# Two-layer gated block with routed experts: the additions of combined groups dealt out beside the tiles, the zeros of the spare rows written at the last turn

## The edit

Three things are moved. The zeros behind the experts' places are issued in `load_experts`, ahead of the experts' weights, and no longer behind the last turn. The eight additions of a group, made in one block after a pair of tiles, are dealt out two beside each of four tiles; they begin one pair of tiles later. The transfers are moved to match: a group's base load and its gathers begin one tile later, and the finished group is stored eight tiles after the place at which its own loads were due, ahead of the base load of the group two behind it, which waits for that store.

```diff
@@ -546,6 +546,11 @@
                     sp.dma_start(base_rows[i - 1], x_out[:, :, :]).then_inc(base_stored.sem, 16)
 
             def load_experts():
+                for h in range(HALVES):
+                    spare = slot_rows[h * REGION + E * CAP:(h + 1) * REGION, :]
+                    sp.dma_start(spare.rearrange("(n p) d -> p n d", p=P),
+                                 zeros[:, :].bitcast(I32).unsqueeze(1).to_broadcast([P, 2 * E, D]))\
+                        .then_inc(spare_filled, 16)
                 sp.wait_ge(st_ready[1].sem, st_ready[1].at(groups - 1, UNITS - 1))
                 for t in range(KT):
                     sp.dma_start(experts_in[t], a["ew1"][t * P:(t + 1) * P, :]).then_inc(w_loaded[2], 16)
@@ -556,11 +561,6 @@
                         .then_inc(w_loaded[3], 16)
 
             turns(run_turn, sp.Fori, load_experts)
-            for h in range(HALVES):
-                spare = slot_rows[h * REGION + E * CAP:(h + 1) * REGION, :]
-                sp.dma_start(spare.rearrange("(n p) d -> p n d", p=P),
-                             zeros[:, :].bitcast(I32).unsqueeze(1).to_broadcast([P, 2 * E, D])).then_inc(spare_filled, 16)
-
             def store_tile(i):
                 sp.wait_ge(r_out.sem, r_out.at(i, 0))
                 sp.dma_start(yg[i // half_tiles][i % half_tiles], r_y[i % 2]).then_inc(r_stored[i % 2].sem, 16)
@@ -581,14 +581,15 @@
 
             for i in range(half_tiles, tiles):
                 g, part = divmod(i - half_tiles - COMBINE_AT, COMBINE_EVERY)
-                if part == 0 and 0 <= g < half_groups:
-                    if g:
-                        store_out(g - 1)
+                if part == 0 and 2 <= g < half_groups + 2:
+                    store_out(g - 2)
+                if part == 1 and 0 <= g < half_groups:
                     if g == 0:
                         sp.wait_ge(base_stored.sem, base_stored.before(groups + 1))
                     load_base(g)
                 store_tile(i)
-            store_out(half_groups - 1)
+            for g in range((half_tiles - 1 - COMBINE_AT) // COMBINE_EVERY - 1, half_groups):
+                store_out(g)
             for i in range(half_groups, groups):
                 load_base(i)
                 if i > half_groups:
@@ -783,7 +784,7 @@
             per_tile = 2 * SEQS // COMBINE_EVERY
             for i in range(half_tiles, tiles):
                 load_rows(i)
-                g, part = divmod(i - half_tiles - COMBINE_AT, COMBINE_EVERY)
+                g, part = divmod(i - half_tiles - COMBINE_AT - 1, COMBINE_EVERY)
                 if 0 <= g < half_groups:
                     if g == 0 and part == 0:
                         pool.wait_ge(tables_made[0], 2)
@@ -1802,20 +1803,24 @@
             rows_low(3, 1)
             hidden_low(2, 0)
             expert_out(1, 0, 1)
-            def combine(i, k):
+            def combine(i, part, parts):
+
                 par, ih = i % 2, i // 2
-                if k == 0:
-                    dve.wait_ge(b_loaded[par].sem, b_loaded[par].at(ih, "base"))
-                    dve.wait_ge(y_loaded[par].sem, y_loaded[par].at(ih, 2 * SEQS - 1))
-                else:
-                    dve.wait_ge(combined_first.sem, combined_first.at(i, 0))
-                for s in range(SEQS):
-                    c = k * SEQS + s
+                per = 2 * SEQS // parts
+                for c in range(part * per, (part + 1) * per):
+                    k, s = divmod(c, SEQS)
+                    if s == 0:
+                        if k == 0:
+                            dve.wait_ge(b_loaded[par].sem, b_loaded[par].at(ih, "base"))
+                            dve.wait_ge(y_loaded[par].sem, y_loaded[par].at(ih, 2 * SEQS - 1))
+                        else:
+                            dve.wait_ge(combined_first.sem, combined_first.at(i, 0))
                     n = i * 2 * SEQS + c
                     ins = dve.scalar_tensor_tensor(out=c_base[par][:, s, :], in0=c_y[par][:, c, :],
                                                    scalar=gate_of[:, n:n + 1], in1=c_base[par][:, s, :],
                                                    op0=ALU.mult, op1=ALU.add)
-                ins.then_inc((combined if k else combined_first).by(0), 1)
+                    if s == SEQS - 1:
+                        ins.then_inc((combined if k else combined_first).by(0), 1)
 
             def two_tiles(ih):
                 rows_low(ih * 2, 0)
@@ -1842,19 +1847,26 @@
             if 2 + TABLE_TILES < half_tiles // 2:
                 with dve.Fori(2 + TABLE_TILES, half_tiles // 2) as ih:
                     two_tiles(ih)
+            def combine_beside(t):
+
+                g, part = divmod(t - half_tiles - COMBINE_AT - COMBINE_EVERY, COMBINE_EVERY)
+                if 0 <= g < half_groups:
+                    combine(g, part, COMBINE_EVERY)
+
             for ih in range(half_tiles // 2, tiles // 2):
-                two_tiles(ih)
-
-                g, part = divmod(2 * ih - half_tiles - COMBINE_AT, COMBINE_EVERY)
-                if part == COMBINE_EVERY - 2 and 0 <= g < half_groups:
-                    combine(g, 0)
-                    combine(g, 1)
+                rows_low(ih * 2, 0)
+                hidden_low(ih * 2 - 1, 1)
+                expert_out(ih * 2 - 2, ih - 1, 0)
+                combine_beside(ih * 2)
+                rows_low(ih * 2 + 1, 1)
+                hidden_low(ih * 2, 0)
+                expert_out(ih * 2 - 1, ih - 1, 1)
+                combine_beside(ih * 2 + 1)
             hidden_low(tiles - 1, 1)
             expert_out(tiles - 2, tiles // 2 - 1, 0)
             expert_out(tiles - 1, tiles // 2 - 1, 1)
             for i in range(half_groups, groups):
-                combine(i, 0)
-                combine(i, 1)
+                combine(i, 0, 1)
 
 
 def kernel(**inputs):
```

## The computation

```python
def _L1_ffn_ref(x, router_w, router_bias, sw1, sw3, sw2, ew1, ew2):
    N_EXPERTS, TOP_K = 8, 2
    xf = x.reshape(-1, C)
    shared_out = jax.nn.silu(xf @ sw1) * (xf @ sw3) @ sw2
    s = jax.nn.sigmoid((xf @ router_w.T).astype(jnp.float32))
    _, topk_idx = jax.lax.top_k(s + router_bias, TOP_K)
    ...
    comb = jnp.einsum('nke,nk->ne', one_hot, gates)
    h = jax.nn.gelu(jnp.einsum('nd,edh->neh', xf, ew1), approximate=False)
    y = jnp.einsum('neh,ehd->ned', h, ew2)
    routed_out = jnp.einsum('ned,ne->nd', y, comb)
    return (shared_out + routed_out).reshape(B, T, C)

x = x + jnp.tanh(g_xattn[0]) * _L0_xattn_ref(_layernorm(x), ctx_1024, ctx_1024, mask)
x = x + jnp.tanh(g_ffn[0]) * _L0_ffn_ref(_layernorm(x), ...)
x = x + jnp.tanh(g_xattn[1]) * _L1_xattn_ref(_layernorm(x), ctx_1024, ...)
x = x + jnp.tanh(g_ffn[1]) * _L1_ffn_ref(_layernorm(x), ...)
```

## Baseline

| What | Value |
|---|---|
| time, median of 3 runs | 4289.99 us (4284.78 to 4290.77) |
| the profiled execution: its own time, its span | 4292.15 us, 4290.3 us |
| busy in the span: PE, DVE, ACT, POOL | 3535.7, 2908.6, 2416.9, 2571.4 us |
| 3420 to 3500 us (last turn): PE, DVE, ACT, POOL busy of 80 us | 49.08, 46.44, 29.98, 53.54 us |
| 3500 to 3600 us (end of the turns, first tiles): the same of 100 us | 64.66, 55.02, 39.39, 33.51 us |
| 3700 to 3800 us (tiles of the first half) | 93.13, 56.49, 51.41, 26.87 us |
| 3900 to 4000 us (tiles of the second half, with combining) | 81.34, 66.68, 43.79, 73.53 us |
| 4150 to 4200 us (the other groups combined), of 50 us | 0.00, 16.14, 0.00, 37.96 us |

### Profiler output for the unedited kernel

One profiled execution on the slowest core, in us unless ns is written; L12 is line 12 of the kernel. 1 busy time (PEld: TensorE's weight loads), 2 busy tenths in 40 slices (PEclk: granted clock), 3 DMA queues, 4 the chain that ended last, 5 costly groups with the idle time before them and its releaser, 6 DMA issues.

```text
span 4290.3 us, 116724 instructions
## 1 busy us (share of the span) xinstructions
PE 3535.7 (82%) x40304; PEld 2591.1 (60%) x40305; DVE 2908.6 (68%) x8203; ACT 2416.9 (56%) x4313; POOL 2571.4 (60%) x3001
## 2 busy tenths in 40 slices
PE   3888989989989988899888888888889758988820
PEld 2566666666666666666666666666666536766620
DVE  4577777777777777777777777777777656556643
ACT  3566666666666666666666666666666434544410
POOL 5466666666666666666666666666666564247756
PEclk9899999999999999999999999999999879999965
DMA  3433333333333333333333333333333134457755
GB/s 97 110 89 88 88 88 89 88 88 89 92 89 93 91 90 88 88 88 89 89 89 89 89 89 89 89 89 89 89 93 81 50 127 144 147 180 249 253 186 191
DMA packets 275358, 462.35 MB, mean 108 GB/s; under 512 B 38262, under 2 KB 130188, under 8 KB 274572
## 3 DMA queue, kind: packets, MB, share of 16 engines
q1 hardware_dynamic: 237196, 345.98, 28.7%
q0 software_dynamic: 37632, 109.10, 8.6%
HBM read 255.72 MB, written 180.36 MB: 102 GB/s over the span
## 4 chain that ended last, share of the span: by engine, by line
POOL 32%; issue 31%; PE 17%; DVE 9%; DMA 5%; ACT 4%; SPq 1%; POOLq 1%; ACTq 0%; DVEq 0%
POOL prob L681 16%; PE ps L1149 4%; PE ps L1163 3%; PE ps L910 3%; POOL key_stack L768 3%; POOL slot_rows L702 3%; DMA query_stack<-queries_laid_out 2%; POOL hid L694 2%; POOL key_rows L715 1%; POOL rstd L671 1%; PE ps L1136 1%; DMA queries_laid_out<-Q_l 1%; ACT xn L1231 1%; DVE negmax L1477 1%; PE ps L900 1%
## 5 line engine op out<-in xcount | busy, mean ns | idle before, releaser
L681 POOL TENSOR_TENSOR prob<-prob 128x512 f16<-128x512 f32 x1024 | 1208.8, 1189 | 170.8 <-ACT prob L1217 168.3
L1477 DVE TENSOR_REDUCE negmax<-ps 128x4 bf16<-128x512 f32 x1024 | 701.3, 685 | 618.8 <-PE ps L849 614.1
L1215 ACT ACTIVATE prob<-ps,lnP 128x512 f32<-128x512 f32 x1024 | 702.1, 686 | 232.4 <-PE ps L879 231.0
L1217 ACT ACTIVATE prob<-ps,lnP 128x512 f16<-128x512 f32 x1024 | 706.6, 690 | 0.0
L900 PE MATMUL ps<-V_h,prob 128*128 128x17 f16 x8192 | 468.5, 172 | 43.0 <-DVE mT L1482 32.0
L900 PEld LDWEIGHTS ps<-V_h,prob 128*128 128x128 f16 x8192 | 417.4, 97 | 112.8 <-issue 38.1
L849 PE MATMUL ps<-key_stack,query_stack 128*128 128x128 f16 x4096 | 410.8, 225 | 25.1 <-DMA query_stack<-queries_laid_out 13.0
L876 PE MATMUL ps<-mT,pick 128*128 128x128 bf16 x4096 | 412.4, 225 | 14.6 <-ACT prob L1217 13.8
L900 PE MATMUL ps<-V_l,prob 128*128 128x17 f16 x4096 | 408.9, 171 | 0.0
L879 PE MATMUL ps<-query_stack,key_stack 128*128 128x256 f16 x2048 | 407.1, 282 | 0.0
L689 POOL TENSOR_TENSOR x_after_c<-att,x_after_b 128x256 f32<-128x256 f32 x128 | 93.0, 726 | 486.5 <-DVE att L1465 486.5
(11 more groups left out here) (281 smaller groups left out, 9381.8 us busy)
## 6 DMA issues: line engine op xcount, KB each, us to landing
query_stack<-queries_laid_out SPq DMA_DIRECT2D x384, 128.0 KB, 4.1
key_stack<-keys_laid_out SPq DMA_DIRECT2D x192, 256.0 KB, 3.9
ydram<-x_ln SPq DMA_DIRECT2D x144, 256.0 KB
x_ln<-in_x SPq DMA_DIRECT2D x32, 512.0 KB, 3.7
ctx_in<-in_ctx SPq DMA_DIRECT2D x32, 512.0 KB, 3.6
queries_laid_out<-Q_h SPq DMA_DIRECT2D x64, 256.0 KB, 2.1
queries_laid_out<-Q_l SPq DMA_DIRECT2D x64, 256.0 KB, 2.4
x_in<-in_x SPq DMA_DIRECT2D x32, 512.0 KB, 5.4
```

The costliest lines, as they stand in the source:

```text
L681: pool.tensor_tensor(PL[:, v % 4, :], P32[:, v % 4, :], PH[:, v % 4, :], ALU.subtract)\
L1215: act.activation(P32[:, v % 4, :], src, ACT.Exp, bias=lnP[:, :], scale=scale)\
L1217: act.activation(PH[:, v % 4, :], src, ACT.Exp, bias=lnP[:, :], scale=scale)\
L1477: dve.tensor_reduce(negmax[:, k % 2, 4 * r:4 * r + 4], ps[:, SQ, :].rearrange("p (c k) -> p c k", c=4), AX, ALU.max, negate=True).then_inc ...
```

## A guess before measuring

GpSimd's wait for the zeros bounds the tiles' start; a chain through base load and VectorE's additions bounds the combining groups, then a buffer loop. 4290 - 16 - 4 = 4270 us, range 4251 to 4282; faster by over 0.2% 0.87.

## Measured

New time over old: 0.9983, so close to no change.

| | before | after |
|---|---|---|
| time, median of 20 runs each | 4288.73 us (4284.42 to 4296.53) | 4281.35 us (4273.7 to 4290.69) |
| ratio, 95% interval | 1 | 0.9983 (0.9976 to 0.999) |
| profiled execution: time, span | 4292.15, 4290.3 us | 4286.37, 4284.6 us |

The kernel became faster by 7.4 us, 0.17% (0.10 to 0.24% by the interval), where 20 us were forecast. The two traces are compared at a few marks; every time is from the start of the span.

A forecast was written before the change was run, and what follows sets the result against it.

The forecast's parts named there:

- The zeros: Start of the expert tiles: issued one turn earlier, they end GpSimd's 16.3 us wait, leaving the last scatter binding; -16 us.
- The combining tiles: Second half's tiles, where 16 groups are combined: dealing out the additions removes their block; 0 to -8 us, likeliest -4.
- a loop through the two buffers of gathered rows: Combining tiles: a group's first gather waits for the last addition of two groups before, with row loads behind it; 16.5 us.
- the base load's wait for a store: Combining tiles: the base load starts later, behind the store of the group two before; no separate size given.
- the way from the gather's release to the next turn: Combining tiles: four gathers and two row loads, 7.3 us, then 3.6 us for the rows and 0.6 us for the turn.
- the length of the loop: Combining tiles: time from one turn through last addition, gathers and row loads to the next turn, 16.5 us.
- The other part of the loop: Combining tiles: turn to last addition, two matmul runs of 1.48 us, copy, additions and gaps; about 5 us, an estimate.
- The sum: Combining tiles: about 5 us, 7.3 us, 3.6 us and 0.6 us added up to a loop of 16.5 us.
- The block of additions: Combining tiles before the change: eight additions on VectorE, in a chain with the 6.9 us base load; 16.8 us a group.
- The floor by GpSimd's twelve issues: Combining tiles: eight gathers at 1.3 us, four row loads at 1.2 us, 15.2 us a group; reaching it gives 24 us.
- The way by which it could fail: Combining tiles: 5 us row loads make the loop 18 us, 14 groups lose 17 us; with late weights, 4293 us.
- Late weights: Expert tiles: weights queued behind the 4 MB of zeros come a little late, part of the no-gain case ending at 4293 us.

## Looking back

### Why the prediction was half right

The main cause of the outcome: moving the zeros gained 13.6 us (measured alone: 4274.66 us against 4288.27 us), and dealing out the additions lost 5 to 7 us of it (alone: 4293.43 us; beside the zeros: 4281.35 us against 4274.66 us), because it made GpSimd's first gather of each group wait for additions that now end late, and GpSimd's row loads stand behind that gather. With a third buffer for the gathered rows, which takes that wait away and leaves the order of all work as it is, the kernel took 4257.91 us; the pace beside the tiles fell from 17.40 to 15.98 us a group.

- **The zeros, forecast -16 us: right, a little too large.** The forecast was that GpSimd's wait of 16.3 us for the zeros would go and the last scatter would bind. It did: the first row load came 0.74 us behind the end of the wait for the scatters, where it had come 16.5 us behind it. The weights, behind the zeros in the queue, landed later and were not waited for. Of the 15.8 us, 14.4 us reached the first tile's result, in the trace after and nearly so with the zeros alone (14.3 us). Of the 1.4 us lost, 0.5 us went between the first row load and TensorE's first product, and 0.9 us between that product and the result's copy, where TensorE was slower for a little longer. In the first 5.2 us from its first turn its granted clock was 0.50 in both (the lower level, 1.2 GHz), in the 5 us that followed 0.97 before and 0.79 after. Before the first tile TensorE had been idle 21.1 us before the change and 5.8 us after.
- **The combining tiles, forecast 0 to -8 us, likeliest -4: wrong side, +5 to +7 us.** The mechanism was named rightly: a loop through the two buffers of gathered rows, from a group's last addition over GpSimd's gather and the row loads behind it to the turn of the tile beside which the next last additions stand. Undoing just this wait (third buffer for the rows) took the group from 17.40 to 15.98 us, and undoing the other candidate, the base load's wait for a store (third buffer for the base), left it at 17.47 us.
- **The step that failed is the way from the gather's release to the next turn, and with it the length of the loop:** 16.5 us forecast against 17.4 us measured, in a place where 16.7 us is break-even. The forecast took this way through GpSimd alone: four gathers and two row loads, 7.3 us, then 3.6 us until the rows are there and 0.6 us for the turn, 11.5 us. In the trace the way is 12.65 us in the round shown (4048.89 - 4036.24; 12.24 us on average of four rounds), and it leaves GpSimd earlier: 2.96 us for two gathers, 3.89 us for the first row load behind them, and then 5.8 us on TensorE, which had stood idle 0.67 us for those rows, to turn them, do the two products due and turn the next tile. Of that, 1.28 us stand between the two products as "issue". The second row load was issued at 4043.07 us, so by the landing times of these rounds (3.65 to 3.89 us) its rows were there by about 4046.9 us, an estimate; TensorE came to turn them at 4048.45 us. The other part of the loop, 5 us from the turn to the last addition, measured 4.73 us to the end of the additions (4053.62 - 4048.89), and 0.26 us more to the next gather (5.18 us in all on average of the four rounds).
- **The sum hid part of the miss.** The 3.6 us run from the start of a load's issue (the load at 4039.20 us starts at that time in the chain and in GpSimd's timeline), so the second load's issue was counted twice; and four gathers at 1.3 us with two row loads at 1.2 us are 7.6 us, not 7.3 us. By its own prices the way through GpSimd is 5.2 + 1.2 + 3.6 + 0.6 = 10.6 us and the loop 15.6 us, 1.8 us short of the measured one. That 16.5 us came nearer is luck.
- **What that is worth:** 0.69 us a group over the 12 groups between the two copies is 8.3 us lost; the tiles ahead of them, whose first groups wait for no buffer, had gained 1.3 us. The forecast needed both ways, the one through GpSimd and the one through TensorE, and the longer one was not written down.
- **The block of additions, which the forecast named as what binds before, fits the runs but is not shown alone:** with the rows' wait gone, the dealt-out additions ran at 15.98 us a group, the block at 16.55 to 16.71 us. The base loads, gathers and stores had moved with the additions, and no run separates the two. The floor by GpSimd's twelve issues, 15.2 us, was not reached.
- **The way by which it could fail** was named: rows that come slower and lengthen the loop, 18 us a group. The loop did lengthen, by 0.9 us of these 1.5 us, mainly through TensorE and not through the rows, which took 3.89 us in the round that was followed, against 3.6 us in the forecast. Late weights, the other part of that case, did not happen. The time, 4281.35 us, lies within the range, 0.6 us from its slow end, with the combining tiles on the wrong side of their term; the chance of 0.87 that the gain exceeds 0.2% rested on the zeros' term alone surviving, and the other term took it below.

The Trainium skill, page "DMA: Bandwidth & Descriptors", section on the anatomy of a DMA on GpSimd's path, says that a semaphore wait is made on the issuing sequencer before the transfer is handed on, and that the DMA engines themselves do not wait. The trace agrees: the row load at 4039.20 us, whose own condition, the turn of the tile two before, was met some 4.6 us earlier (4033.95 + 0.60), was issued only after GpSimd had waited 2.54 us for the addition and issued two gathers.

GpSimd's timeline after shows this, with the row loads (L761) on both sides of the wait:

```profile
4032.75 0.94 POOL L761 DMA_INDIRECT x_after_a<-slot_rows,ridx  x1 [0.30 <-issue]
4036.24 0.95 POOL L769 DMA_INDIRECT key_stack<-ydram,yidx  x1 [2.54 <-DVE ctx_in L1819]
4037.49 1.40 POOL L769 DMA_INDIRECT key_stack<-ydram,yidx  x1 [0.30 <-issue]
4039.20 1.08 POOL L761 DMA_INDIRECT x_after_a<-slot_rows,ridx  x1 [0.30 <-issue]
```

What stays open: why 1.0 to 1.6 us of "issue" stand between TensorE's two products after it has waited for rows; no run took that apart. By the kernel's order, the second product at 4046.97 us waits for an operand that VectorE had finished at 4042.65 us and for a copy finished before that, so it was neither of these.

### What to carry to other kernels

Spreading a block of work out over later steps also moves its last piece, and with it the moment at which its buffers come free. Look for the engine that waits for that buffer and for what stands behind the wait in its order: here a 2 us wait of a gather held up row loads that had nothing to do with it, and one more buffer was worth 23 us, most of it beside the tiles. When the old and the new loop come out within a few per cent of each other, go through the new one by every engine that it can pass and take the longest way, and give a forecast range that reaches to both sides of break-even.

### What the runs showed of the hardware

The 4 MB of zeros, whose wait cost 16.3 us behind the last turn, cost nothing visible inside it: from the addition early in that turn to the end of the wait for the last scatters it took 82.16 us with the zeros inside (3526.86 - 3444.70) and 82.19 us without (3524.05 - 3441.86). The weights behind them took 9.4 to 12.7 us to land, against 5.7 to 9.0 us before, and nothing waited for them. Row loads of 256 KB took 3.65 to 3.89 us from issue to landing in four rounds of the loop with the DMA engines 0.76 busy (3876 to 4080 us), against 3.61 us at the start of the tiles before the change: in these rounds the traffic made them hardly slower. Single loads took longer (5.90 us at 3824.91 us, 5.47 us at 4084.87 us); why is not shown.
